# Inverse roots of the layer norms as exponential of minus half the logarithm, in five stages of a four-layer kernel

## The diff under test

In the channel mix, attention, the feed-forward and grouped attention, VectorE's reciprocal of the root and the wait ahead of it go. ScalarE's square root becomes a logarithm of the same operand, and behind it, after a wait on its own semaphore, ScalarE writes the exponential of minus half the logarithm and signals VectorE.

```diff
 # channel mix, VectorE
         def scale(b):
-            dve.wait_ge(std_done, b + 1)
-            nc.vector.reciprocal(rstd[:], std[:]).then_inc(rstd_done, 1)
             dve.wait_ge(rstd_done, b + 1)
             for ft in range(FT):
 # channel mix, ScalarE
         def root(b):
             act.wait_ge(var_full, b + 1)
-            nc.scalar.activation(std[:], var_bank[:], ACT.Sqrt, bias=eps_t[:]).then_inc(std_done, 1)
+            nc.scalar.activation(std[:], var_bank[:], ACT.Ln, bias=eps_t[:]).then_inc(std_done, 1)
+            act.wait_ge(std_done, b + 1)
+            nc.scalar.activation(rstd[:], std[:], ACT.Exp, scale=-0.5).then_inc(rstd_done, 1)
 # attention, VectorE (layer_scale); the feed-forward's scale and grouped attention's layer_scale alike
-            dve.wait_ge(std_done, b + 1)
-            nc.vector.reciprocal(std[:], std[:]).then_inc(rstd_done, 1)
             dve.wait_ge(rstd_done, b + 1)
 # attention and grouped attention, ScalarE (root)
-            nc.scalar.activation(std[:], std[:], ACT.Sqrt).then_inc(std_done, 1)
+            nc.scalar.activation(std[:], std[:], ACT.Ln).then_inc(std_done, 1)
+            act.wait_ge(std_done, b + 1)
+            nc.scalar.activation(std[:], std[:], ACT.Exp, scale=-0.5).then_inc(rstd_done, 1)
 # feed-forward, ScalarE (root)
-            nc.scalar.activation(std[:], var_bank[:], ACT.Sqrt, bias=eps_t[:]).then_inc(std_done, 1)
+            nc.scalar.activation(std[:], var_bank[:], ACT.Ln, bias=eps_t[:]).then_inc(std_done, 1)
+            act.wait_ge(std_done, b + 1)
+            nc.scalar.activation(std[:], std[:], ACT.Exp, scale=-0.5).then_inc(rstd_done, 1)
```

## The computation

```
def layer_norm(x, w, b):
    mu = mean(x); var = mean(square(x - mu))
    return (x - mu) * rsqrt(var + EPS) * w + b

a  = layer_norm(x);  x = x + attention(a, context) @ cproj       # layer 0
m  = layer_norm(x);  x = x + gelu(m @ fc + fc_b) @ proj + proj_b
x1 = x + time_mix(layer_norm(x))                                  # layers 1 and 3
xc = layer_norm(x1); sx = shifted(xc) - xc
x  = x1 + sigmoid((xc + sx * r) @ Wr) * (square(relu((xc + sx * k) @ Wk)) @ Wv)
x  = layer_norm(x + grouped_attention(x, context))                # layer 2
```

## Where the time went without the edit

| what | before |
|---|---|
| time, median of 3 | 4757.66 us |
| profiled execution, its time | 4753.33 us |
| its span | 4751.7 us |
| mean granted clock of TensorE | 0.912 |
| TensorE busy (matmul) | 3971.8 us, 84% |
| VectorE busy | 3119.2 us, 66% |
| ScalarE busy | 1502.0 us, 32% |
| GpSimd busy | 1741.4 us, 37% |

### Profiler output for the unedited kernel

The page is one execution under the profiler, slowest core; times in us unless marked ns, Lnnn a source line. Parts: engine busy times, 40 slices in busy tenths (PEclk is TensorE's granted clock), DMA queues, the critical chain, the costliest instruction groups (busy, mean ns, idle before and its releaser), DMA issues. The chain is left out here.

```text
span 4751.7 us, 50703 instructions
## 1 busy us (share of the span) xinstructions
PE 3971.8 (84%) x16610; PEld 1762.5 (37%) x16610; DVE 3119.2 (66%) x3761; ACT 1502.0 (32%) x1721; POOL 1741.4 (37%) x927
## 2 busy tenths in 40 slices
PE   6988999779987888886765998998988688888668
PEld 2333333257752222222542333333433223222146
DVE  4766676533325788885655777776774488888754
ACT  1323233331211222222312545454554122232232
POOL 1655556710005656653630000000000355656454
PEclk8999999889998999997887999999999788999889
DMA  3111111010010000001033140322210100000000
GB/s 130 52 34 52 40 60 37 17 72 1 0 63 17 22 19 21 17 22 54 18 122 58 46 90 13 84 51 65 60 24 11 68 16 24 16 23 18 14 37 27
DMA packets 74024, 191.64 MB, mean 40 GB/s; under 512 B 12016, under 2 KB 34288, under 8 KB 67760
## 3 DMA queue, kind: packets, MB, share of 16 engines
q1 hardware_dynamic: 69744, 163.34, 12.4%
q0 software_dynamic: 4032, 25.17, 1.6%
HBM read 144.82 MB, written 42.99 MB: 40 GB/s over the span
## 5 line engine op out<-in xcount | busy, mean ns | idle before, releaser
L2390 DVE TENSOR_REDUCE gq_mx<-gq_dve_bank 128x1 f32<-128x512 f32 x1024 | 659.1, 686 | 140.6 <-PE gq_dve_bank L2170 106.9
L2565 ACT ACTIVATE gq_probs<-gq_score 128x1024 f32<-128x1024 f32 x512 | 506.3, 1023 | 512.6 <-PE gq_score L2188 510.4
L1564 POOL TENSOR_TENSOR at_total<-at_total,at_probs 128x1024 f32<-128x1024 f32 x192 | 449.6, 2378 | 68.5 <-ACT at_probs L1524 68.5
L1524 ACT ACTIVATE at_probs<-at_score 128x1024 f32<-128x1024 f32 x256 | 250.8, 1021 | 588.6 <-PE at_score L1236 538.5
L709 POOL TENSOR_TENSOR L3tm_states<-L3tm_states,L3tm_r 128x1024 f32<-128x1024 f32 x128 | 301.3, 2354 | 269.7 <-DVE L3tm_states L459 269.6
L709 POOL TENSOR_TENSOR L1tm_states<-L1tm_states,L1tm_r 128x1024 f32<-128x1024 f32 x128 | 301.3, 2354 | 268.8 <-DVE L1tm_states L459 268.5
L2170 PE MATMUL gq_dve_bank<-gq_k_st,gq_q_st 48*128 48x512 f32 x1024 | 259.5, 503 | 126.8 <-DVE gq_mx L2390 98.2
L1405 DVE TENSOR_REDUCE at_mx<-at_dve_bank 128x1 f32<-128x512 f32 x512 | 316.5, 683 | 45.1 <-PE at_dve_bank L1219 43.0
L459 DVE TENSOR_TENSOR_SCAN L1tm_states<-L1tm_w,L1tm_kv_bank 128x1024 f32<-128x1024 f32 x128 | 292.1, 2282 | 45.2 <-PE L1tm_out_bank L320 38.5
L459 DVE TENSOR_TENSOR_SCAN L3tm_states<-L3tm_w,L3tm_kv_bank 128x1024 f32<-128x1024 f32 x128 | 292.1, 2282 | 43.5 <-PE L3tm_out_bank L320 37.3
L2074 POOL CAST gq_q_hi<-gq_qf 128x512 fp32r<-128x512 f32 x16 | 9.7, 609 | 827.2 <-DVEq L2377 827.2
(11 more groups left out here) (405 smaller groups left out, 7719.0 us busy)
## 6 DMA issues: line engine op xcount, KB each, us to landing
at_k_st<-k_parts SPq DMA_DIRECT2D x48, 256.0 KB, 4.5
gq_q_st<-q_parts SPq DMA_DIRECT2D x96, 128.0 KB, 4.4
at_ctxT<-context SPq DMA_DIRECT2D x4, 2048.0 KB, 7.3
k_parts<-at_k_part SPq DMA_DIRECT2D x16, 512.0 KB, 2.6
L1tm_v_st<-v_parts SPq DMA_DIRECT2D x16, 512.0 KB, 3.4
L1cm_mask_b<-L_mask SPq DMA_DIRECT2D x4, 2048.0 KB, 7.2
gq_ctxT<-context POOLq DMA_DIRECT2D x4, 2048.0 KB, 9.6
gq_mask<-L_mask POOLq DMA_DIRECT2D x16, 512.0 KB, 5.5
```

Source lines behind the costliest of these rows:

```text
L1524: nc.scalar.activation(probs[i % 4][:], score[unit][:], ACT.Exp, scale=SCALE).then_inc(score_free, 1)
L1564: nc.gpsimd.tensor_tensor(heads, probs[unit][:] if kt == 1 else heads, probs[i % 4][:], ALU.add)\
L2390: nc.vector.tensor_reduce(mx[:, h, qt, half:half + 1], full(base)[:], AX_X, ALU.max).then_inc(dve_free, 1)
L2565: nc.scalar.activation(probs[i % 4][:], score[unit][:], ACT.Exp).then_inc(score_free, 1)
```

## Timing with the edit

The edit hardly moved the run time (-0.42%).

The changed kernel takes 4734.16 us (median of 6 runs, 4721.39 to 4738.03) against 4751.27 us before (6 runs); the ratio is 0.9958 with a 95% interval of 0.9946 to 0.997. That is 17.1 us less by the medians, and 14 to 26 us by the interval. The profiled execution took 4738.03 us, its span is 4736.4 us, and TensorE's mean granted clock is 0.909 (before 0.912).

A forecast was written before the change was run, and what follows sets the result against it. Waits behind VectorE's reciprocal, chiefly TensorE's in grouped attention and attention, were taken to bound the kernel. Terms 5.8 + 0.3 + 10 + 4.7 = about 21 us, from 4757.7 to 4737 us, range 4722 to 4750.

The forecast's parts named there:

- grouped attention: Three inner scales: reciprocal and scale keep the maxima back, TensorE stands 5.50 us; without the reciprocal 3 x 3.3 = 10 us less.
- the inner batches of attention: Attention's three inner batches: TensorE waits 1.58 us for the shift behind the scale; 3 x 1.6 = 4.7 us less.
- the heads of the channel mixes: First batch of both channel mixes, waiting for its own norm: scale starts sooner, 1.44 us less at each.
- the head of the feed-forward: Feed-forward's first batch: a rounding stands ahead of the shift on ScalarE, so only 0.3 us less.
- perhaps more if TensorE then keeps its clock: Grouped attention's inner scales: possible gain beyond the 10 us if TensorE's clock holds; no size given.
- The price of the pair: Where a batch waits for its norm: 0.63 us exponential plus 1.28 us table load replace the 3.35 us reciprocal, 1.44 us less.
- Both functions in one table: Rival: one table serves logarithm and exponential, waits at heads and tail shrink a further 1.28 us each, 4732 us; chance 0.05.
- 5.8 us at two heads of channel mixes, the head of attention and the tail of grouped attention: Four places where a batch waits for its own norm: root's end to scale shortens by 1.44 us each, 5.8 us.
- Nothing in the inner batches of feed-forward and channel mixes: No gain there: VectorE idles 7.34 us behind the channel mixes' scale anyway; TensorE's loop hides it in the feed-forward.
- the rival that gave 4775 us: TensorE waits for ScalarE's extra 1.91 us in nine inner batches, maxima hide VectorE's gain: 17 us more; slower given 0.04.

## Afterwards

### Why the prediction was right

The forecast was 4737 us, and 4734.16 us were measured. That the two times lie so near is in part luck: the forecast took 21 us off 4757.7 us, the median of the three runs known then, and six runs put the kernel before at 4751.27 us, so that the gain by the medians is 17.1 us. The two largest terms held, grouped attention and the inner batches of attention. One step failed, the heads of the channel mixes, and one small term, the head of the feed-forward, was mis-sized.

**The main cause.** In grouped attention VectorE stopped to take a reciprocal of 3.34 us ahead of the maxima for which TensorE waits. Without it TensorE's wait at the three inner scales fell from 5.50 to 2.12 us, 10.1 us in all, and the stretch around them from 760.9 to 750.6 us. The forecast had 10 us for it. In all traces of kernels with nothing put back TensorE waits 50.3 to 50.5 us for maxima in this stretch where the kernel has the change there and 60.1 to 61.8 us where it has not. It is the larger part of the 17.1 us; with the change in grouped attention alone the kernel took 7 us less, between 1 and 13. That VectorE's time was the cause is shown by putting it back: with two reciprocals whose result nobody reads ahead of each of these scales those waits were 68.8 us, the stretch took 770.7 us and the kernel was as slow as before (ratio 1.0001, 0.9988 to 1.0014). With one put back they were 60.9 us, each of the three waits was 5.50 us again and the stretch took 756.4 us; the kernel's time rose by only 3 us by the ratios, with an interval that also holds 10. TensorE waited less for a transfer in that trace (3.0 us in place of 12.7), for a reason that is open. The forecast's "perhaps more if TensorE then keeps its clock" is not shown: the clock fell at these scales all the same, to 0.5, the lower of its two levels, for 6.8 to 10.3 us at each before and for 6.8 to 6.9 us after, and the first products after the wait took 0.79 to 0.80 us both before and after. Over the whole stretch TensorE's products took 3.9 us less at a mean clock of 0.96 in place of 0.95, but its waits other than for maxima were 3.8 us longer, and kernels without the change there had clocks of 0.95 to 0.96 as well.

**Attention.** The forecast was 4.7 us in three inner batches, where TensorE waited 1.58 us for a shift behind the scale. Those waits are gone, and the last weighting product (the last of attention's products with the values) starts at 930.3 us in place of 934.9. Over all traces it starts at 928.2 us on average in the six kernels with the change there and at 933.9 us in the four without, 5.6 us sooner, about 1.1 us of it at the head (below). With the change in attention alone the kernel's ratio was 0.9992 (0.998 to 1.0004), which holds 4.7 us and nothing as well.

**The price of the pair.** The forecast put 0.63 us and a table load of 1.28 us in place of 3.35 us. The trace has 631 ns and 1283 ns, and where a batch waits for its own norm the way from the root's start to the scale fell from 4.10 to 2.67 us in the channel mix and from 4.05 to 2.61 us at the tail of grouped attention, 1.43 and 1.44 us. Both functions in one table, the rival with a chance of 0.05, did not come: each of the 20 logarithms and each of the 20 exponentials had a load of its own. The Trainium skill, "ScalarE: Activation LUTs", section "Table sets: the hidden batching unit", counts one load for this pair; the trace disagrees, and the measurement decides.

**Failed in part: 5.8 us at two heads of channel mixes, the head of attention and the tail of grouped attention.** The forecast let each of these four places gain the 1.44 us by which the scale starts sooner. The step failed for the channel mixes, with 2.9 of the 5.8 us: it left out what the pair delays on ScalarE. Their scale does start 1.43 us sooner, but behind the pair ScalarE rounds the first weight matrix and GpSimd then splits it, so that this split starts 4.49 us after the root's start in place of 2.55, and now the fourth scale begins 0.16 us behind it and is held by all of it: the four scales took 7.00 us in place of 5.47, they end 9.67 us after the root's start where they ended 9.58, and the first product starts 25.3 us after it, where it was 25.2 us. With the split held back the scales took 2.74 us, but the split then slowed VectorE's next large instruction from 2.29 to 5.22 us, and 0.6 us were won. With the change in the channel mixes alone the kernel's ratio was 1.0003 (0.9994 to 1.0012). At the head of attention the queries' product starts 6.20 us after the root in place of 7.65, but its eight matmuls then took 6.66 us in place of 5.30 (over all traces 5.84 to 6.66 us with the change there and 5.30 to 5.91 us without); over all traces the first weighting product starts at 99.7 us on average with the change there (98.6 to 100.8) and at 100.9 us without (99.5 to 102.3), 1.1 us sooner, in ranges that overlap. At the tail of grouped attention the 1.44 us came whole: from the last layer mean to the first product of the next time mix it is 20.0 to 20.1 us in the five traces with the change there and 21.4 to 21.6 us in the five without.

**Mis-sized: 0.3 us at the head of the feed-forward.** Its first product started 6.1 us after the root in place of 7.8, 1.7 us sooner. The forecast took ScalarE, where a rounding of weights stands ahead of the shift, for the bound. But the product waits for VectorE's split of the shifted norm, VectorE takes all four scales before that split, and it reached the split 1.6 us sooner. Of the 1.7 us 1.1 were lost again at once: over the 29.1 us from the first product TensorE's mean granted clock was 0.65 where it had been 0.74, as the view of this window of the changed kernel shows (us, then busy time of PE, PEld, DVE, ACT and POOL, then the clock).

```profile
984.00:1013.10 29.10, 21.67 (x59) 15.55 (x60) 22.17 (x12) 14.70 (x12) 16.38 (x3) 0.65 0.00 1
```

It was the clock and not ScalarE's longer pair: in the two traces with the change there whose clock was 0.72 in this window the products from first to last took 387.3 to 387.4 us, as before (387.4), and in the four with 0.64 to 0.65 they took 388.4 to 388.5 us. From the first mean to the last product the feed-forward is 0.6 us shorter; over all traces that is 414.5 to 416.1 us with the change there and 415.1 to 416.7 us without.

**Nothing in the inner batches of feed-forward and channel mixes.** This held. In the channel mix VectorE only waits longer for the shift (8.79 us where it was 7.34), and in the feed-forward ScalarE's outputs stand 6.45 us apart across the root and 5.60 us behind it, before and after alike. So the rival that gave 4775 us, in which TensorE waits for ScalarE's extra 1.91 us in nine batches, is not seen.

With the terms as measured, 10.1 us in grouped attention, 5.6 us in attention with its head, 0.6 us in the feed-forward and 1.4 us at the tail of grouped attention make 17.7 us, against 17.1 us by the medians; the forecast's terms made 20.8 us. What no run settled: feed-forward, attention and channel mixes changed together made 0.39% (0.26 to 0.52), but one by one only 0.12% in all.

### What to carry to other kernels

A slow instruction on an engine that is not the busiest lengthens the kernel where it stands in that engine's order ahead of work that TensorE waits for, here by its own length, and cost nothing where the engine idled behind it; the same swap was worth 10 us in one stage and none in another. Ahead of such a swap, look at what the freed instruction will then run beside, and at what the added work delays on the engine that takes it on: here ScalarE's pair put off a rounding, and with it a split on GpSimd, which then lay on the scale. When a gain is a few tenths of a per cent, compare the length of the stage in many traces, since it can show what the kernel's time can't.

### What the runs showed of the hardware

**VectorE and GpSimd shut each other out.** In the changed kernel one scale of 128x512, else 0.75 us, took 5.01 us beside GpSimd's split of 4.62 us: the group of that instruction has its shortest, median and longest time in ns.

```profile
L860 DVE SCALAR_TENSOR_TENSOR L1cm_u<-L1cm_u,L1cm_vec,L1cm_rstd x16: 746/750/5009, 2254.3 to 2402.6; 128x512 f32<-128x512 f32 x16
```

It was not slowed in part but held nearly for the split's whole length: it began 0.16 us after the split and ended 0.56 us after the split's end. GpSimd was held in the same way: with the first split put off, the second took 6.55 us beside VectorE's shifted difference, in place of 4.89. The Trainium skill, "SBUF — State Buffer", section "SBUF: two separate sides", says that a VectorE instruction with two inputs in SBUF and a GpSimd instruction that reads SBUF share a port pair as an exclusive lock, which the one that starts first holds for the whole instruction; the trace agrees, and it holds for the shifted difference too (2.29 us alone, 5.22 us beside the split).

**Most of the scatter goes with TensorE's granted clock.** On one chip 23 runs of the kernel before went from 4737.05 us at a mean clock of 0.915 to 4768.75 us at 0.906. A line through all runs of all kernels has 2.6 us for 0.001 of clock. At an equal clock the whole change is worth 17.0 us (standard error 1.2), grouped attention alone 7.2 (0.9), attention alone 0.9 (0.9), the feed-forward alone 2.3 (0.9) and the channel mixes alone 0.1 (0.9). If the change itself raised the clock, such a comparison takes that gain out; whether it did is not shown.

**An unchanged stage has steps.** The first time mix took 715.3 to 716.1 us in five traces, 719.5 to 720.1 in three and 723.5 in two: steps of about 4 us, as large as a whole term of the forecast. They go with the mean granted clock of the stretch, 0.92 in the five, 0.91 in the three and 0.90 in the two. All five short ones are of kernels with the change in attention, two stages earlier; the sixth such kernel, the changed one itself, is at 723.5 us, and the four without that change are at 719.5 us or more. Whether the change in attention brings the shorter step is not shown by ten traces.
